# Experts' first layer of a hybrid block, two steps at a time, with the two low-weight products in the two halves of the rows

## The chip, the cores and the metric

The kernel runs on one core of a Trainium2 chip. The metric is the device time of one execution in microseconds; the kernel before took 3280.43 us (median of three runs, 3279.76 to 3285.6).

## The reference, cut to what matters

A batch of 16 images (192 channels, 32 by 32) goes through a convolutional attention block, a causal attention block over groups of tokens, and a layer of four experts. Only the experts matter here: each of the 16 x 1024 tokens is sent to its two best experts, and each expert is a two-layer network from 192 to 768 to 192.

```
scores = einsum('bsd,de->bse', x, gate_w) + gate_b
probs = softmax(scores); mask = the top 2 of 4; masked = probs*mask / sum
h = gelu(einsum('bsd,edh->ebsh', x, w1) + b1)      # 192 -> 768
y = einsum('ebsh,ehd->ebsd', h, w2) + b2           # 768 -> 192
out = einsum('bse,ebsd->bsd', masked, y)
```

## The kernel before

The convolution and the attention of the 16 images come first. Then comes the experts' stage, the only part that the change touches. The routed tokens lie sorted by expert in blocks of 512 tokens (`BANK`), 67 blocks in all (`NBLK`). Every block `r` is worked off in six steps `j` (`J`), one for each 128 of the 768 hidden channels, so that a step has a number `n = 6 r + j` and there are 402 steps (`NT`).

Numbers are kept as a rounded high part and a low part (what is missing), so that a product of two such numbers is hi*hi + hi*lo + lo*hi. The tokens of a block are transposed to 192 channels x 512 tokens. The first 128 channels are `X0` (high) and `X2` (low). The last 64 channels stand twice, in rows 0 to 63 and 64 to 127; `X1` holds their high part in rows 0 to 63 and their low part in rows 64 to 127. The weights of the first layer have four parts of 768 columns: 0 and 1 are high and low of the first 128 channels, 2 and 3 are high and low of the last 64 channels, each also twice, in both halves of the rows.

**The first layer, `up(n)`** is five products of 128x128 weights with 512 columns, added up in PSUM bank `n % 2`: X0 by parts 0 and 1, X2 by part 0, X1 by parts 2 and 3. Of the last one only rows 0 to 63 are needed.

**ScalarE** then takes the Gelu of that bank twice: into `g32`, and rounded into `g_hi`. VectorE's `low_part` takes their difference `g_lo`. These buffers hold two steps each.

**The second layer, `down(n)`** has eight products, four of `g_hi` with 384 columns (high and low weights side by side) and four of `g_lo` with 192 columns, added up over the six steps of a block in four of five accumulator banks (2 to 6). VectorE's `answer` adds the bias and writes the rows once a block is done.

**Bank 7 (`LATE`)** is shared. It takes the transposes of the next block's tokens (`x_transposes`, two halves of four), which ScalarE (`high_x`) and VectorE (`low_x`) copy out into the X buffers, and the transposes of finished output (`out_transposes`), in the 32 blocks that have such a unit. Its next use has to wait until the copies of the one before are done (`late_free`, which waits for `xT_lo` and `xT_hi`).

TensorE works in the order of its program. Before, it issues `up(n + 1)`, then transposes if the step has any (tokens at j = 1 and 3, output at j = 4 and 5), then `down(n)`. At the start of a block it loads the expert's number from `tab` into a register; `down(n)` for j = 0 is cut into two halves with `up(n + 2)` between them, since the accumulators of its second half are answered late. Every engine waits on semaphores for what it reads and for the buffers that it overwrites.

Of the kernel before, what the change touches and what calls it, by code (L numbers as in the profile page):

```python
# [5 lines left out]
F32 = mybir.dt.float32  # L6
F32R = mybir.dt.float32r
# [8 lines left out]
P = 128  # L16
BANK = 512


def hybrid_block_kernel(nc, x, ln_g, ln_b, conv_w, conv_bias_row, conv_taps, conv_bias, alpha_rows, w_f_t, b_f,  # L20
# [36 lines left out]
    NBLK = 2 * B * N // BANK + E - 1  # L57
    OPENED = 2 * N // BANK
    NT = NBLK * J
    W1L = HID  # L60
    WL = 4 * W1L + J * 2 * C
    BL = J + C
# [12 lines left out]
    with ExitStack() as ctx:  # L75
# [174 lines left out]
        X2 = [sb(f"X2_lo{n}", [P, BANK], F32R) for n in range(2)]  # L250
        xhat2_at.append(at("xhat2_1", [P, NC, C], F32, place[0]))
        assert place[0] + 4 * NC * C <= R + 12 * K
        place[0] = max(place[0], R + 22 * K)
        g32 = sb("g32", [P, 2, BANK])
        g_hi = sb("g_hi", [P, 2, BANK], F32R)
        g_lo = sb("g_lo", [P, 2, BANK], F32R)
        y_sb2 = [sb(f"y_rows{n}", [P, TPC, C]) for n in range(2)]
        got = [sb(f"got{n}", [P, TPC, 2, C]) for n in range(2)]
        tt_sb = [sb(f"tokens{n}", [P, TPC, C]) for n in range(2)]
        outs_a = [sb(f"outs_a{n}", [P, BANK]) for n in range(2)]  # L260
        outs_b = [sb(f"outs_b{n}", [CB, BANK]) for n in range(2)]
        assert base + place[0] <= nc.sbuf_usable_end, (base + place[0], nc.sbuf_usable_end)
        cur_early = at("cur_early", [P, 4 * W1L], F32R, place[0] - 2 * 4 * (BANK + BANK))
        assert place[0] - 2 * 4 * (BANK + BANK) + 4 * 4 * W1L <= A_END
        ctx.enter_context(nc.sbuf_tensor("whole_map", [P, max(A_END, place[0]) // 4], F32))
        ps = ctx.enter_context(nc.psum_tensor("ps", [P, 8 * BANK], F32))

# [638 lines left out]
        def _(dve):  # L906
# [519 lines left out]

            def low_part(n):
                dve.wait_ge(gelu_sb, n + 1)
                v.tensor_tensor(g_lo[:, n % 2, :], g32[:, n % 2, :], g_hi[:, n % 2, :].bitcast(F32),  # L1429
                                ALU.subtract).then_inc(lo_sb, 1)  # L1430

            def low_x(r, half):
                dve.wait_ge(xT_hi, 2 * r + half + 1)
                if half == 0:
                    v.tensor_tensor(X2[r % 2][:, :], bank(LATE), X0[r % 2][:, :].bitcast(F32), ALU.subtract
                                    ).then_inc(xT_lo, 1)
                else:
                    v.tensor_tensor(X1[r % 2][64:P, :], bank(LATE)[64:P, :], X1[r % 2][64:P, :].bitcast(F32),
                                    ALU.subtract).then_inc(xT_lo, 1)

            def answer(r, pair):
# [30 lines left out]
            low_x(0, 1)  # L1472
            for n in range(NT):
                r, j = n // J, n % J
                if j == 0 and r:
                    answer(r - 1, 0)
                low_part(n)
                if j == 0 and r:
                    answer(r - 1, 1)
                late_route(n)  # L1480
                if j in (2, 4) and r + 1 < NBLK:
                    low_x(r + 1, j // 4)
                if j == J - 1 and r + 1 in UNIT_OF:
                    for kk, a in TERMS[0:2]:
                        combine(UNIT_OF[r + 1], kk, a)
                if j in (1, 2, 3) and r in UNIT_OF:
                    for kk, a in TERMS[2 * j:2 * j + 2]:
                        combine(UNIT_OF[r], kk, a)
# [9 lines left out]
        def _(act):  # L1498
# [145 lines left out]
            def high_x(r, half):  # L1644
                act.wait_ge(xT_ps, 2 * r + half + 1)
                if r >= 2:
                    act.wait_ge(up_ps, J * (r - 1))
                a.activation((X0, X1)[half][r % 2][:, :], bank(LATE), ACT.Copy).then_inc(xT_hi, 1)

            def outputs(u, part):  # L1650
                act.wait_ge(outT_ps, 2 * u + part + 1)
# [8 lines left out]
            for n in range(NT):  # L1660
                r, j = n // J, n % J
                act.wait_ge(up_ps, n + 1)
                if j == 0:
                    act.wait_ge(bcur_sb, r + 1)
                if n >= 2:
                    wait_down(act, n - 2)
                    act.wait_ge(lo_sb, n - 1)
                b1 = bcur[r % 2][:, j:j + 1]
                a.activation(g32[:, n % 2, :], bank(n % 2), ACT.Gelu, bias=b1)  # L1669
                a.activation(g_hi[:, n % 2, :], bank(n % 2), ACT.Gelu, bias=b1).then_inc(gelu_sb, 1)  # L1670
                if j in (2, 4) and r + 1 < NBLK:
                    high_x(r + 1, j // 4)
                if j == 5 and r in UNIT_OF:
                    outputs(UNIT_OF[r], 0)
                if j == 0 and r - 1 in UNIT_OF:
                    outputs(UNIT_OF[r - 1], 1)
            if NBLK - 1 in UNIT_OF:
                outputs(UNIT_OF[NBLK - 1], 1)
# [7 lines left out]
        def _(pe):  # L1686
# [318 lines left out]
            def late_free(use):  # L2005

                n = LATE_USES.index(use)
                if not n:
                    return
                kind, idx, part = LATE_USES[n - 1]  # L2010
                if kind == "x":
                    pe.wait_ge(xT_lo, 2 * idx + part + 1)
                    pe.wait_ge(xT_hi, 2 * idx + part + 1)
                elif kind == "count":
                    pe.wait_ge(count_sb, B)
                else:
                    pe.wait_ge(outs_sb, 2 * idx + part + 1)
# [16 lines left out]
                                       ident[:, :])  # L2034
                last.then_inc(outT_ps, 1)

            def up(n):
                r, j = n // J, n % J
                if n >= 2:
                    pe.wait_ge(gelu_sb, n - 1)  # L2040
                if j == 0:
                    pe.wait_ge(cur_ld[r % 2], 16 * (r // 2 + 1))
                    pe.wait_ge(xT_hi, 2 * (r + 1))
                    pe.wait_ge(xT_lo, 2 * (r + 1))
                w = weights_of(r)
                x0, x1, x2 = X0[r % 2], X1[r % 2], X2[r % 2]
                for m, (act_part, part) in enumerate(((x0, 0), (x0, 1), (x2, 0), (x1, 2), (x1, 3))):
                    last = t.matmul(bank(n % 2), w[:, W1L * part + P * j:W1L * part + P * (j + 1)], act_part[:, :],  # L2048
                                    start=m == 0, stop=m == 4)
                last.then_inc(up_ps, 1)  # L2050

            def down(n, pairs, expert):

                r, j = n // J, n % J
                w2j = w_all[:, bass.ds(expert, 1), 4 * W1L + 2 * C * j:4 * W1L + 2 * C * (j + 1)].rearrange(
                    "p e f -> p (e f)")
                pe.wait_ge(gelu_sb, n + 1)
                for pair in pairs:
                    for tt in (2 * pair, 2 * pair + 1):
                        if j == 0:  # L2060
                            pos = TPC * r + tt - 5
                            if pos >= 0:
                                pe.wait_ge(yrow_sb, 2 * (pos // TPC) + pos % TPC // 2 + 1)
                        t.matmul(bank(acc_bank(r, tt))[:, 0:2 * C], g_hi[:, n % 2, P * tt:P * (tt + 1)], w2j,  # L2064
                                 start=j == 0, stop=False, skip_group_check=True)
                    if pair == 0:
                        pe.wait_ge(lo_sb, n + 1)
                    for tt in (2 * pair, 2 * pair + 1):
                        last = t.matmul(bank(acc_bank(r, tt))[:, 0:C], g_lo[:, n % 2, P * tt:P * (tt + 1)],  # L2069
                                        w2j[:, 0:C], start=False, stop=j == J - 1, skip_group_check=True)  # L2070
                    if j == J - 1:
                        last.then_inc(acc_ps, 1)
                    elif pair == 1:
                        last.then_inc(down_ps, 1)

            for half in range(2):
                x_transposes(0, half)
            up(0)
            for n in range(NT):
                r, j = n // J, n % J  # L2080
                begins = r > 0 and j == 0
                if r == FRONT and j == 0:
                    pe.wait_ge(table_sb, 1)
                if j == 0:
                    expert = pe.value_load(tab[0:1, expert_col(r):expert_col(r) + 1], min_val=0, max_val=E - 1)
                if n + 1 < NT and not (r > 0 and j == 1):
                    up(n + 1)
                if j in (1, 3) and r + 1 < NBLK:
                    x_transposes(r + 1, j // 3)
                if j in (4, 5) and r in UNIT_OF:  # L2090
                    out_transposes(UNIT_OF[r], j - 4)
                if begins:
                    down(n, [0], expert)
                    up(n + 2)
                    down(n, [1], expert)
                else:
                    down(n, [0, 1], expert)
                if n == 4:
                    counts(B - 1)
            for u in range(len(UNITS)):  # L2100
                if finish_block(u) >= NBLK:
                    for part in range(2):
# [55 lines left out]
```

## Time and profile before

| | |
|---|---|
| median of three runs | 3280.43 us |
| the profiled execution | 3286.35 us, with a span of 3284.4 us |
| experts' stage in it | 2207.5 to 3242.2 us, 1034.7 us |
| TensorE busy, whole span | 93% |
| TensorE busy in the experts' stage | 1024.55 us |
| granted TensorE clock, whole span | 0.988 of full speed |

PE stands for TensorE's products, PEld for its loads of weights, which run ahead of the products. Products overlap one another in the records, since each has a latency longer than the distance to the next; so the price of a product is read from the distance of starts, or from the chain of work, and not from its duration.

### The profile page before, as it was taken

To read this page: it belongs to the slowest core of one execution; us is meant where nothing else is said; L and a number is where in the kernel's file an instruction comes from. 1 tells how busy PE (TensorE), PEld (TensorE's weight loads), DVE (VectorE), ACT (ScalarE), POOL (GpSimd) and SP (SyncE) were. 2 spreads that over 40 slices of the span, in tenths; PEclk is the share of its full clock that TensorE was granted. 3 is DMA by queue.
4 is the path that set the end of the run, shared out by engine and by line. 5 is a ranking of instruction groups with operands and counts; after the bars stand their busy time and mean duration, and the time that the engine had idled before them with its cause. 6 is when DMAs were issued, how large, how long until landed. Compare 5 with 4: busy or idle time off the path is not lost.

```text
span 3284.4 us, 72525 instructions
## 1 busy us (share of the span) xinstructions
PE 3069.6 (93%) x26642; PEld 2351.2 (72%) x26642; DVE 2203.7 (67%) x5632; ACT 1870.8 (57%) x3996; POOL 877.6 (27%) x1142
## 2 busy tenths in 40 slices
PE   4999999999999999999999999989999999999995
PEld 1767667666666676766766667668888888888884
DVE  3777677677776777777767877665565555555553
ACT  0548466475574664745647548465555555555553
POOL 2112303313123032131331322352133233233233
PEclk9999999999999999999999999999999999999997
DMA  7446445464464554644545446345676677677673
GB/s 181 133 117 174 127 119 150 122 159 122 125 167 114 142 139 111 180 116 127 150 117 160 121 120 177 100 140 172 187 228 217 203 217 220 202 218 222 199 217 118
DMA packets 256517, 519.83 MB, mean 158 GB/s; under 512 B 70919, under 2 KB 161991, under 8 KB 246521
## 3 DMA queue, kind: packets, MB, share of 16 engines
q1 hardware_dynamic: 222878, 453.58, 49.3%
q0 software_dynamic: 29184, 59.81, 6.1%
q8 instruction: 217, 3.56, 0.5%
q10 hardware_dynamic: 4107, 1.81, 0.3%
q14 instruction: 131, 1.07, 0.1%
HBM read 242.82 MB, written 117.71 MB: 110 GB/s over the span
## 4 chain that ended last, share of the span: by engine, by line
PE 68%; DVE 13%; issue 10%; ACT 3%; POOL 3%; DMA 2%; SPq 1%; DVEq 0%; ACTq 0%; POOLq 0%
PE ps L2048 14%; PE ps L1859 9%; PE ps L2064 9%; PE ps L1847 5%; PE ps L1724 5%; PE ps L2069 5%; PE ps L1808 3%; PE ps L1881 3%; PE ps L1891 2%; PE ps L2024 2%; PE ps L1816 2%; ACT p_sb L1544 2%; DVE minus_max L1095 1%; PE ps L1899 1%; PE ps L2033 1%
## 5 line engine op out<-in xcount | busy, mean ns | idle before, releaser
L1095 DVE TENSOR_REDUCE minus_max<-ps 128x1 f32<-128x128 f32 (+7 forms) x768 | 571.7, 749 | 225.7 <-PE ps L1849 215.2
L1544 ACT ACTIVATE p_sb<-ps,minus_max 128x128 f32<-128x128 f32 (+7 forms) x768 | 570.2, 743 | 42.3 <-DVE minus_max L1095 38.9
L1859 PE MATMUL ps<-ident,p_sb 128*128 128x128 f32 x3456 | 532.8, 279 | 43.5 <-ACT p_sb L1544 15.3
L1429 DVE TENSOR_TENSOR g_lo<-g,g_hi 128x512 fp32r<-128x512 f32 x402 | 281.6, 701 | 362.4 <-ACT g_hi L1670 362.4
L1669 ACT ACTIVATE g<-ps,bcur 128x512 f32<-128x512 f32 x402 | 277.0, 689 | 432.8 <-PE ps L2048 427.5
L1558 ACT ACTIVATE PT<-ps 128x512 f32<-128x512 f32 (+3 forms) x768 | 397.3, 517 | 134.4 <-PE ps L1859 125.4
L1859 PEld LDWEIGHTS ps<-ident,p_sb 128*128 128x128 f32 x3456 | 371.5, 142 | 98.3 <-issue 35.9
L2064 PE MATMUL ps<-w_all,g_hi 128*128 x1608 | 436.5, 352 | 1.7 <-DVE y_rows L1453 1.6
L1847 PE MATMUL ps<-KS,QS 96*128 96x512 f32 (+3 forms) x1152 | 395.0, 402 | 22.6 <-ACT p_sb L1544 19.5
L1724 PE MATMUL ps<-ring,wconv 125*32 125x512 f32 (+1 forms) x3072 | 357.2, 603 | 15.8 <-DMA ring<-padded_scratch 15.8
L817 POOL DMA_INDIRECT routed_rows<-xhat,slot x256 | 254.6, 995 | 349.1 <-issue 346.5
L878 POOL DMA_INDIRECT got<-expert_rows,slot x256 | 258.4, 1009 | 326.1 <-issue 265.4
L765 POOL COPY inverse_wide<-inverse_sums 128x192 f32<-128x192 f32 x128 | 44.2, 346 | 1023.5 <-DVE inverse_sums L1116 1023.5
L2069 PE MATMUL ps<-w_all,g_lo 128*128 x1608 | 292.2, 263 | 0.3 <-DVE g_lo L1429 0.3
L2069 PEld LDWEIGHTS ps<-w_all,g_lo 128*128 128x128 f32 x1608 | 289.3, 188 | 3.0 <-DVE g_lo L1429 1.2
L2064 PEld LDWEIGHTS ps<-w_all,g_hi 128*128 128x128 f32 x1608 | 263.9, 191 | 26.6 <-DVE y_rows L1453 2.4
L1670 ACT ACTIVATE g_hi<-ps,bcur 128x512 fp32r<-128x512 f32 x402 | 273.7, 681 | 0.0
L2048 PE MATMUL ps<-X_hi,cur 128*128 128x512 f32 x780 | 255.6, 409 | 7.1 <-ACT g_hi L1670 4.9
L1847 PEld LDWEIGHTS ps<-KS,QS 96*128 96x128 f32 x1152 | 197.7, 196 | 71.3 <-ACT p_sb L1544 42.8
L2048 PE MATMUL ps<-X,cur 128*128 128x512 f32 x780 | 244.6, 395 | 0.0
L1724 PEld LDWEIGHTS ps<-ring,wconv 125*32 125x32 f32 (+1 forms) x3072 | 93.3, 110 | 207.5 <-issue 193.9
L1108 DVE COPY PT<-ps 128x128 f32<-128x128 f32 (+3 forms) x384 | 184.4, 480 | 68.4 <-PE ps L1859 68.3
(293 smaller groups left out, 5465.6 us busy)
## 6 DMA issues: line engine op xcount, KB each, us to landing
ring<-padded_scratch SPq DMA_DIRECT2D x576, 204.0 KB
cur<-w_all SPq DMA_DIRECT2D x65, 1536.0 KB, 7.1
routed_rows<-zero_rows SPq DMA_DIRECT2D x67, 384.0 KB, 5.1
xgt<-routed_rows SPq DMA_DIRECT2D x67, 384.0 KB, 4.1
expert_rows<-y_rows SPq DMA_DIRECT2D x67, 384.0 KB, 3.3
padded_scratch<-xpad SPq DMA_DIRECT2D x32, 435.0 KB, 3.6
x_sb<-x SPq DMA_DIRECT2D x16, 768.0 KB, 5.5
KS<-QKh SPq DMA_DIRECT2D x128, 96.0 KB
```

What stands on the lines that cost most here:

```text
L1095: v.tensor_reduce(nmx[:, qc, h:h + 1], score_place(n), AX, ALU.max, negate=True).then_inc(mx_sb, 1)
L1429: v.tensor_tensor(g_lo[:, n % 2, :], g32[:, n % 2, :], g_hi[:, n % 2, :].bitcast(F32), ALU.subtract).then_inc(lo_sb, 1)
L1544: a.activation(p_sb[n % NP][:, 0:P * (qc + 1)], score_place(n), ACT.Exp, bias=nmx[:, qc, h:h + 1], accum_out=ls[:, qc, h:h + 1]).then_inc( ...
L1558: a.activation(PT[h][:, k0:k0 + nb, :], bank(pass_bank(t))[:, 0:P * nb].rearrange("p (k q) -> p k q", q=P), ACT.Copy).then_inc(PT_act, 1)
L1669: a.activation(g32[:, n % 2, :], bank(n % 2), ACT.Gelu, bias=b1)
L1670: a.activation(g_hi[:, n % 2, :], bank(n % 2), ACT.Gelu, bias=b1).then_inc(gelu_sb, 1)
L1724: last = t.matmul(bank(2 * (r % 2) + nh)[W * j:W * (j + 1), :], wconv[s][0:KROWS[s], h, c0:c0 + W], rhs, start=s == 0, stop=s == 1, skip_g ...
L1847: t.matmul(o[:, k0:k0 + keys], QS[0:96, qc // TPC, h, P * (qc % TPC):P * (qc % TPC + 1)], KS[0:96, h, k0:k0 + keys], start=True, stop=k0 + ...
L1859: last = t.transpose(bank(pass_bank(piece))[:, P * k:P * (k + 1)], p_sb[n % NP][:, P * (k0 + k):P * (k0 + k + 1)], ident[:, :])
L2048: last = t.matmul(bank(n % 2), w[:, W1L * part + P * j:W1L * part + P * (j + 1)], act_part[:, :], start=m == 0, stop=m == 4)
L2064: t.matmul(bank(acc_bank(r, tt))[:, 0:2 * C], g_hi[:, n % 2, P * tt:P * (tt + 1)], w2j, start=j == 0, stop=False, skip_group_check=True)
L2069: last = t.matmul(bank(acc_bank(r, tt))[:, 0:C], g_lo[:, n % 2, P * tt:P * (tt + 1)], w2j[:, 0:C], start=False, stop=j == J - 1, skip_grou ...
```

## The change

`up(n)` becomes `up_pair(p)`, for the steps 2p and 2p + 1. Each step still has its four products of 128 rows (X0 by parts 0 and 1, X2 by part 0, X1 by part 2), in banks 0 and 1. The two products with part 3 now use 64 rows each and stand last: the first step's in rows 0 to 63 with `X1`, the second's in rows 64 to 127 with a new buffer `X3`, which holds the high part of the last 64 channels in its lower rows. So each of the 201 pairs has ten products, eight of 128 rows and two of 64.

`X3` is written by ScalarE with a copy of all 128 rows, and a further copy of 64 rows fills rows 0 to 63 of `X1`; `high_x` of the second half thus has two copies. `g_hi` and `g_lo` hold three steps (`GS`). TensorE's order is, for an even step n: `up_pair(n/2 + 1)`, then `down(n)`, then `down(n + 1)`. Token transposes stand behind the `down` of j = 0 and of j = 1, output transposes behind that of j = 3 and of j = 5. `high_x` and `low_x` come at j = 2 and 3, and `answer`'s two halves at j = 0 and 1. The halved `down` at the start of a block is gone. The rest of the diff places buffers.

```
-                dve.wait_ge(xT_hi, 2 * r + half + 1)
+                dve.wait_ge(xT_hi, 3 * r + half + 1)
...
-                    v.tensor_tensor(X1[r % 2][64:P, :], bank(LATE)[64:P, :], X1[r % 2][64:P, :].bitcast(F32),
+                    v.tensor_tensor(X1[r % 2][64:P, :], bank(LATE)[64:P, :], X3[r % 2][64:P, :].bitcast(F32),
...
-                if j == 0 and r:
-                    answer(r - 1, 0)
                 low_part(n)
-                if j == 0 and r:
-                    answer(r - 1, 1)
+                if j in (0, 1) and r:
+                    answer(r - 1, j)
                 late_route(n)
-                if j in (2, 4) and r + 1 < NBLK:
-                    low_x(r + 1, j // 4)
+                if j in (2, 3) and r + 1 < NBLK:
+                    low_x(r + 1, j - 2)
...
-                a.activation((X0, X1)[half][r % 2][:, :], bank(LATE), ACT.Copy).then_inc(xT_hi, 1)
+                a.activation((X0, X3)[half][r % 2][:, :], bank(LATE), ACT.Copy).then_inc(xT_hi, 1)
+                if half:
+                    a.activation(X1[r % 2][0:CB, :], bank(LATE)[0:CB, :], ACT.Copy).then_inc(xT_hi, 1)
...
+                if n >= GS:
+                    wait_down(act, n - GS)
                 if n >= 2:
-                    wait_down(act, n - 2)
                     act.wait_ge(lo_sb, n - 1)
...
-                if j in (2, 4) and r + 1 < NBLK:
-                    high_x(r + 1, j // 4)
+                if j in (2, 3) and r + 1 < NBLK:
+                    high_x(r + 1, j - 2)
...
+            def up_pair(p):
+                r, j = 2 * p // J, 2 * p % J
+                w = weights_of(r)
+                x0, x1, x2, x3 = X0[r % 2], X1[r % 2], X2[r % 2], X3[r % 2]
...
+                for q in range(2):
+                    if p:
+                        pe.wait_ge(gelu_sb, 2 * p + q - 1)
+                    for m, (act_part, part) in enumerate(((x0, 0), (x0, 1), (x2, 0), (x1, 2))):
+                        if (j, q, m) == (0, 0, 3):
+                            pe.wait_ge(xT_hi, 3 * (r + 1))
+                            pe.wait_ge(xT_lo, 2 * (r + 1))
+                        t.matmul(bank(q), w[:, W1L * part + P * (j + q):W1L * part + P * (j + q + 1)], act_part[:, :],
+                                 start=m == 0, stop=False, skip_group_check=True)
+                for q, (rows, x1_hi) in enumerate(((slice(0, CB), x1), (slice(CB, P), x3))):
+                    t.matmul(bank(q), w[rows, W1L * 3 + P * (j + q):W1L * 3 + P * (j + q + 1)], x1_hi[rows, :],
+                             start=False, stop=True, skip_group_check=True).then_inc(up_ps, 1)
...
             for n in range(NT):
                 r, j = n // J, n % J
-                begins = r > 0 and j == 0
+                if j % 2 == 0 and n + 2 < NT:
+                    up_pair(n // 2 + 1)
                 if r == FRONT and j == 0:
                     pe.wait_ge(table_sb, 1)
                 if j == 0:
                     expert = pe.value_load(tab[0:1, expert_col(r):expert_col(r) + 1], min_val=0, max_val=E - 1)
-                if n + 1 < NT and not (r > 0 and j == 1):
-                    up(n + 1)
-                if j in (1, 3) and r + 1 < NBLK:
-                    x_transposes(r + 1, j // 3)
-                if j in (4, 5) and r in UNIT_OF:
-                    out_transposes(UNIT_OF[r], j - 4)
-                if begins:
-                    down(n, [0], expert)
-                    up(n + 2)
-                    down(n, [1], expert)
-                else:
-                    down(n, [0, 1], expert)
+                down(n, [0, 1], expert)
+                if j in (0, 1) and r + 1 < NBLK:
+                    x_transposes(r + 1, j)
                 if n == 4:
                     counts(B - 1)
+                if j in (3, 5) and r in UNIT_OF:
+                    out_transposes(UNIT_OF[r], (j - 3) // 2)
```

## Rows read from the trace of the kernel before

**Rows 1.** The page: busy time by engine, and the chain that ended last.
```profile
PE 3069.6 (93%) x26642; PEld 2351.2 (72%) x26642; DVE 2203.7 (67%) x5632; ACT 1870.8 (57%) x3996; POOL 877.6 (27%) x1142
...
PE 68%; DVE 13%; issue 10%; ACT 3%; POOL 3%; DMA 2%; SPq 1%; DVEq 0%; ACTq 0%; POOLq 0%
```

**Rows 2.** Windows: the experts' stage; busy us (instructions) by engine, granted clock, DMA.
```profile
core 0: us, PE busy (x) PEld busy (x) DVE busy (x) ACT busy (x) POOL busy (x), PEclk, DMA share, GB/s
...
2207.50:3242.20 1034.70, 1024.55 (x5982) 912.80 (x5983) 599.45 (x1369) 601.90 (x995) 287.22 (x321) 1.00 0.68 207
```

**Rows 3.** Groups by line from 2207 us on: busy us, mean ns, idle before.
```profile
L1669 ACT ACTIVATE g<-ps,bcur 128x512 f32<-128x512 f32 x402 | 277.0, 689 | 432.8 <-PE ps L2048 427.5 <-PE ps L2069 5.1
```

**Rows 4.** Chain of work from 2600 to 2605 us: start, us, what.
```profile
2600.78 0.44 PE ps L2024 x4
...
2602.33 1.18 PE ps L2048 x5
2603.51 0.35 PE ps L2064 x2
2603.86 0.20 PE ps L2069 x2
2604.06 0.37 PE ps L2064 x2
2604.43 0.20 PE ps L2069 x2
```

**Rows 5.** Timeline of the same step: start us, us, engine, line.
```profile
2602.89 0.63 PE L2048 MATMUL ps<-X,cur 128*128 128x512 f32 x2
...
2603.55 0.69 ACT L1669 ACTIVATE g<-ps,bcur 128x512 f32<-128x512 f32 x1 [0.93 <-PE ps L2048]
...
2604.14 0.68 ACT L1670 ACTIVATE g_hi<-ps,bcur 128x512 fp32r<-128x512 f32 x1
```

**Rows 6.** Timeline at 132 us: a product of 64 rows between products of more.
```profile
132.21 0.50 PE L1908 MATMUL ps<-wproj_a,aT 128*128 128x196 f32 x2
...
132.64 0.29 PEld L1909 LDWEIGHTS ps<-wproj_b,aT 64*128 64x128 f32 x2 [0.23 <-issue]
132.64 0.60 PE L1909 MATMUL ps<-wproj_b,aT 64*128 64x196 f32 x2
...
133.16 0.19 PEld L1847 LDWEIGHTS ps<-KS,QS 96*128 96x128 f32 x1 [0.23 <-issue]
133.16 0.44 PE L1847 MATMUL ps<-KS,QS 96*128 96x384 f32 x1
```

**Rows 7.** Timeline at 139 us: the same lines with 128 rows.
```profile
139.66 0.36 PEld L1909 LDWEIGHTS ps<-wproj_b,aT 128*128 128x128 f32 x2
...
139.82 0.49 PE L1909 MATMUL ps<-wproj_b,aT 128*128 128x196 f32 x2
```

**Rows 8.** Groups by line and shape, whole span: line 1909 in its two shapes.
```profile
L1909 PE MATMUL ps<-wproj_b,aT 128*128 128x196 f32 x224 | 55.7, 331 | 0.0
...
L1909 PE MATMUL ps<-wproj_b,aT 64*128 64x196 f32 x32 | 9.5, 378 | 0.0
```

**Rows 9.** Timeline at 208 us: convolution, four products of 32 columns of weights.
```profile
208.64 0.13 PEld L1724 LDWEIGHTS ps<-ring,wconv 100*32 100x32 f32 x4 [0.30 <-issue]
...
209.07 0.13 PEld L1724 LDWEIGHTS ps<-ring,wconv 100*32 100x32 f32 x4 [0.30 <-issue]
```

**Rows 10.** Timeline at 2203 us: block 0's token transposes, with nothing between them.
```profile
2203.34 0.66 PE L2024 MATMUL ps<-ident,xgt 128*128 128x128 f32 x4 [0.45 <-DVE t_sb L1135]
...
2204.04 0.60 ACT L1648 ACTIVATE X_hi<-ps 128x512 fp32r<-128x512 f32 x1 [2.59 <-PE ps L2024]
...
2204.67 0.69 DVE L1435 TENSOR_TENSOR X_lo<-ps,X_hi 128x512 fp32r<-128x512 f32 x1 [0.56 <-ACT X_hi L1648]
...
2205.41 0.66 PE L2024 MATMUL ps<-ident,xgt 128*128 128x128 f32 x4 [1.41 <-DVE X_lo L1435]
```

**Rows 11.** Waits from 2207.5 us on: us in total, times, longest.
```profile
PEld ps L2033 <- DVE X L1438: 14.8, 29, 0.6
...
PEld ps L2048 <- ACT g_hi L1670: 8.6, 21, 0.5
```

More of the change, by code:

```diff
@@ L59, in hybrid_block_kernel @@
     NT = NBLK * J
+    GS = 3
     W1L = HID
@@ L252, in hybrid_block_kernel @@
         assert place[0] + 4 * NC * C <= R + 12 * K
+        X3 = [at(f"X3_hi{n}", [P, BANK], F32R, R + 12 * K + 2 * K * n) for n in range(2)]
         place[0] = max(place[0], R + 22 * K)
         g32 = sb("g32", [P, 2, BANK])
-        g_hi = sb("g_hi", [P, 2, BANK], F32R)
-        g_lo = sb("g_lo", [P, 2, BANK], F32R)
+        g_hi = sb("g_hi", [P, GS, BANK], F32R)
+        g_lo = sb("g_lo", [P, GS, BANK], F32R)
         y_sb2 = [sb(f"y_rows{n}", [P, TPC, C]) for n in range(2)]
+        got_at = place[0]
         got = [sb(f"got{n}", [P, TPC, 2, C]) for n in range(2)]
@@ L262, in hybrid_block_kernel @@
         assert base + place[0] <= nc.sbuf_usable_end, (base + place[0], nc.sbuf_usable_end)
-        cur_early = at("cur_early", [P, 4 * W1L], F32R, place[0] - 2 * 4 * (BANK + BANK))
-        assert place[0] - 2 * 4 * (BANK + BANK) + 4 * 4 * W1L <= A_END
+        cur_early = at("cur_early", [P, 4 * W1L], F32R, R + 52 * K)
+        assert got_at <= R + 52 * K and R + 52 * K + 4 * 4 * W1L <= place[0]
         ctx.enter_context(nc.sbuf_tensor("whole_map", [P, max(A_END, place[0]) // 4], F32))
@@ L1428, in low_part @@
                 dve.wait_ge(gelu_sb, n + 1)
-                v.tensor_tensor(g_lo[:, n % 2, :], g32[:, n % 2, :], g_hi[:, n % 2, :].bitcast(F32),
+                v.tensor_tensor(g_lo[:, n % GS, :], g32[:, n % 2, :], g_hi[:, n % GS, :].bitcast(F32),
                                 ALU.subtract).then_inc(lo_sb, 1)
             def low_x(r, half):
-                dve.wait_ge(xT_hi, 2 * r + half + 1)
+                dve.wait_ge(xT_hi, 3 * r + half + 1)
                 if half == 0:
@@ L1669, in _ @@
                 a.activation(g32[:, n % 2, :], bank(n % 2), ACT.Gelu, bias=b1)
-                a.activation(g_hi[:, n % 2, :], bank(n % 2), ACT.Gelu, bias=b1).then_inc(gelu_sb, 1)
-                if j in (2, 4) and r + 1 < NBLK:
-                    high_x(r + 1, j // 4)
+                a.activation(g_hi[:, n % GS, :], bank(n % 2), ACT.Gelu, bias=b1).then_inc(gelu_sb, 1)
+                if j in (2, 3) and r + 1 < NBLK:
+                    high_x(r + 1, j - 2)
                 if j == 5 and r in UNIT_OF:
                     outputs(UNIT_OF[r], 0)
-                if j == 0 and r - 1 in UNIT_OF:
+                if j == 1 and r - 1 in UNIT_OF:
                     outputs(UNIT_OF[r - 1], 1)
@@ L2012, in late_free @@
                     pe.wait_ge(xT_lo, 2 * idx + part + 1)
-                    pe.wait_ge(xT_hi, 2 * idx + part + 1)
+                    pe.wait_ge(xT_hi, 3 * idx + 2 * part + 1)
                 elif kind == "count":
@@ L2035, in out_transposes @@
                 last.then_inc(outT_ps, 1)
[L2037 to L2040, printed above, removed]
+            def up_pair(p):
+                r, j = 2 * p // J, 2 * p % J
+                w = weights_of(r)
+                x0, x1, x2, x3 = X0[r % 2], X1[r % 2], X2[r % 2], X3[r % 2]
                 if j == 0:
                     pe.wait_ge(cur_ld[r % 2], 16 * (r // 2 + 1))
[L2043 to L2050, printed above, removed]
+                    pe.wait_ge(xT_hi, 3 * r + 1)
+                    pe.wait_ge(xT_lo, 2 * r + 1)
+                for q in range(2):
[10 more added lines that the diff above has]
+                             start=False, stop=True, skip_group_check=True).then_inc(up_ps, 1)
             def down(n, pairs, expert):
@@ L2063, in down @@
                                 pe.wait_ge(yrow_sb, 2 * (pos // TPC) + pos % TPC // 2 + 1)
-                        t.matmul(bank(acc_bank(r, tt))[:, 0:2 * C], g_hi[:, n % 2, P * tt:P * (tt + 1)], w2j,
+                        t.matmul(bank(acc_bank(r, tt))[:, 0:2 * C], g_hi[:, n % GS, P * tt:P * (tt + 1)], w2j,
                                  start=j == 0, stop=False, skip_group_check=True)
@@ L2068, in down @@
                     for tt in (2 * pair, 2 * pair + 1):
-                        last = t.matmul(bank(acc_bank(r, tt))[:, 0:C], g_lo[:, n % 2, P * tt:P * (tt + 1)],
+                        last = t.matmul(bank(acc_bank(r, tt))[:, 0:C], g_lo[:, n % GS, P * tt:P * (tt + 1)],
                                         w2j[:, 0:C], start=False, stop=j == J - 1, skip_group_check=True)
@@ L2077, in _ @@
                 x_transposes(0, half)
-            up(0)
+            up_pair(0)
             for n in range(NT):
                 r, j = n // J, n % J
-                begins = r > 0 and j == 0
+                if j % 2 == 0 and n + 2 < NT:
+                    up_pair(n // 2 + 1)
                 if r == FRONT and j == 0:
```

## The prediction

> **What bounds the kernel now.** I read the page first. TensorE is busy for 93% of the span and carries 68% of the chain that ended last [rows 1]. The windows then show that in the experts' stage it is busier still, 1024.55 of 1034.7 us at the full granted clock of 2.4 GHz, with ScalarE at 602 us and VectorE at 599 us [rows 2]. ScalarE's Gelu waits for the first layer's products for 427.5 us in all [rows 3]. So in this stage TensorE sets the end: what the change adds to or takes from TensorE's own time, or puts before it as a wait, is the change of the whole time. The stage ends near the span's end, and what follows it is not touched.
>
> The chain of work gives the price of TensorE's parts, as distances between products and not as their overlapping durations [rows 4]. The five products of one step's first layer take 1.18 us, 0.235 us each. The second layer takes 0.35 + 0.20 + 0.37 + 0.20 = 1.12 us. Four transposes take 0.44 us. A plain step is 2.30 us, and 402 of them with the transposes nearly fill the stage, so there is little idle time to hide anything in.
>
> **The change, part by part.**
>
> *The two 64-row products.* Before, a pair of steps has two products with part 3, 2 x 0.235 = 0.47 us. If the two halves of the array work side by side, one product's time is left, 0.235 us, and a pair saves 0.235 us. No row of before shows two products in different halves of the rows. The nearest are the convolution's, four products in different columns of the array: one group of four starts 0.43 us after the other, and its four loads lie within 0.13 us [rows 9]. Line 1909's product of 196 columns follows its neighbour by 0.49 - 0.33 = 0.16 us [rows 7, 8], which for the 512 columns of the convolution would be 0.16 x 512/196 = 0.42 us (an estimate); so four cost there what one costs. I take side by side; the other end, one after the other, costs 0.235 us more for each pair.
>
> *Going into 64 rows and back.* This is the dear part, and before shows it, once for each image. With 128 rows, line 1909's load of weights starts 0.16 us ahead of its product, beside the product before it [rows 7]. With 64 rows the load waits: the last product of line 1908 starts at 132.21 + 0.50 - 0.33 = 132.38 us, and the load only at 132.64, after 0.23 us of idle time, 0.07 us before that product ends [rows 6]. That is 0.26 us from start to start where 0.16 was usual, so 0.10 us is lost. The load then stands in the open: the two products of the 64-row shape last 378 ns in the mean against 331 [rows 8], which is 2 x 47 = 94 ns on the first of them. Going in thus costs 0.10 + 0.09 = 0.19 us. Going back looks the same: the second 64-row product starts at 132.64 + 0.60 - 0.33 = 132.91, and line 1847's load comes at 133.16, again after 0.23 us idle [rows 6]; 0.25 us less 0.16, and the open load's 0.1, are 0.19 us. The experts' products of 512 columns last 0.63 - 0.235 = 0.395 us [rows 5] and follow at 0.235; if the next load starts 0.07 us before the end, each change of shape loses 0.395 - 0.07 - 0.235 = 0.09 us, near the 0.10 above, so I carry the price over. A pair goes in and comes back once: 0.38 us. With the 0.235 us that one product's time leaves, that is 0.615 us against 0.47, or +0.145 us for a pair and +29 us for the 201 pairs. The bounds are -47 us (no price for changing the shape) and +76 us (the price, and one after the other).
>
> The Trainium skill, TensorEngine Tiling (Array Packing), section Tiling Modes, says that changing the tiling mode, not only the tile, drains TensorE. It names the drain alone; by it without the load in the open, a pair would pay 2 x 0.10 us, come to 0.435 us and save 7 us over the 201 pairs. The row shows the drain and the load behind it, so I keep the row.
>
> *The second half of the token transposes.* Before, two steps lay between the halves; now only `down(1)` does. Both use bank 7, so the second half waits for ScalarE's copy and VectorE's subtraction of the first. Block 0 shows this chain with nothing else on it: the transposes start at 2203.34, the copy at 2204.04, the subtraction at 2204.67, the next transposes at 2205.41, 2.07 us in all [rows 10]. TensorE now covers 0.44 us of transposes and 1.12 us of `down(1)`. So 0.51 us stays open in each of 66 blocks: +34 us. That the copy stands behind the Gelu of j = 2 on ScalarE adds nothing: this Gelu starts as the pair ends, its two activations take some 1.2 us [rows 5], and the transposes end 1.12 + 0.66 us after it. Behind the waiting transposes on TensorE's queue are `up_pair(4, 5)` and all that follows, so nothing fills the hole. Bounds: 0 if something covers it, +74 us if ScalarE stands one activation (0.6 us) late.
>
> *What is taken away.* At a block's start TensorE loads the expert's number between `down(5)` and `up(1)`, and the next weights come late, 21 times for 8.6 us, put down to the Gelu [rows 11]. Now eight or more products stand queued before `down(0)`, which alone needs the number. The output transposes waited at j = 4 for VectorE's subtraction of the tokens' second half, 29 times for 14.8 us of weight loads [rows 11]; less the 0.235 us by which a load runs ahead, 0.51 - 0.235 = 0.275 us each is lost to the products, 8 us. They come now behind `down(3)`, more than four us after that subtraction. Together -17 us; at worst 0, if the load of the number finds no cover.
>
> *What I cost at nothing.* The two banks now turn over by pairs. From the last product of a pair ScalarE needs 3 x 0.59 + 0.68 = 2.45 us for four activations [rows 5]; TensorE has two `down`, 2.24 us, and four products on the first bank, 0.94 us, before it overwrites the second. Some 0.5 us are spare after the latencies; each 0.1 us beyond them would cost 20 us over 201 pairs. The added copy is 66 x at most 0.6 us = 40 us on ScalarE; it falls into its wait for the pair of j = 4 and 5, and would cost those 40 us without that cover. The third buffers, and `answer` moved to two steps, are covered by the 435 us in which VectorE is idle in the stage [rows 2]. Of what is queued behind a wait, SP's store of a finished block and POOL's copy of the biases come about one step later; both are needed a block later, six steps on. The token loads on SP are released earlier, as both transposes stand earlier.
>
> **The sum** is +29 + 34 - 17 = +46 us. The profiled execution of 3286.35 us would become 3332 us (span 3330); its 3286.35 is above the median of 3280.43 by 6 us, with the same work, so I add the sum to the median: **3326 us**.
>
> **The rivals.**
>
> *Faster: the shape changes at no price* (chance 0.13). In both halves the loads are taken early, as with 128 rows [rows 7]: -47 + 34 - 17 = -30 us, 3250 us. It decides below 0.075 us for a change of shape: there a pair saves 0.47 - 0.235 - 2 x 0.075 = 0.085 us, and 201 pairs save the 17 us by which the new wait outweighs those taken away. Against it speak the 32 products of 64 rows, two for each image [rows 8]; for it, that these products come in one pass where line 1909 has two. The Trainium skill, TensorE: Matmul & The Clock Gate, Part 3, section Measured speedup vs the span model, would have it so: a pack lasts one product plus some 4 ns for each further tile. No run here shows that for rows, and rows 6 speak against the part that it leaves out.
>
> *Drain without the open load* (0.08): 201 x (0.235 + 2 x 0.10 - 0.47) = -7 us, and -7 + 34 - 17 = +10 us, 3290 us.
>
> *Not side by side* (0.12): 29 + 47 + 34 - 17 = +93 us, 3373 us. The 64-row products would each stream alone; rows 9 speak against it for columns.
>
> *The transposes' wait is covered* (0.08): 29 - 17 = +12 us, 3292 us. No work stands in the order that could do so.
>
> *The forecast* has 0.55, with a range of its own of 3312 to 3345 us (shape changes of 0.15 to 0.22 us, a wait of 0.45 to 0.6 us). 0.04 is left for others, most of them slower, such as banks that turn over too slowly.
>
> **The range** leaves out the faster case and the slowest part of the rest: 3285 to 3374 us. A change under 0.2%, 6.6 us, can't be told from none. Faster takes the first rival and a little of the others: 0.14; same: 0.08; slower: 0.78.
>
> **What would show it.** In the profile after, the 64-row loads of the first layer should have idle time before them and the load of the next `down` too, some 0.2 us each; the two 64-row products should start within 0.01 us of one another; the token transposes should show about 0.5 us of wait on VectorE's X_lo in each block, 66 times; the waits of rows 11 should be gone. The experts' stage should be 1081 us long with TensorE less busy in it. The prediction is wrong if the weights for 64 rows are loaded beside the products of 128, if the two products are 0.2 us apart, or if Gelu of the second bank becomes TensorE's wait.

## The result, and the profile after

The changed kernel takes 3328.8 us (median of four runs, 3322.9 to 3332.18); the kernel before took 3282.47 us on the same chip. The ratio is 1.0131, with a 95% interval of 1.0114 to 1.0148. The forecast was 3326 us.

The page shows TensorE as the bound as before, with the same share, and a lower share for its loads of weights.

```profile
PE 3095.2 (93%) x26642; PEld 2300.3 (69%) x26642; DVE 2209.2 (67%) x5632; ACT 1916.6 (58%) x4063; POOL 872.8 (26%) x1142
...
PE 67%; DVE 13%; issue 10%; ACT 4%; POOL 2%; DMA 2%; SPq 1%; DVEq 0%; ACTq 0%; POOLq 0%
```

What lies ahead of the experts varies by some 9 us between profiled executions, so I measure the stage by itself, from the first product of the first layer to the start of the last product of the second. The groups by line show both (duration min/median/max in ns, first and last start in us); the first two rows are of the kernel before, the last two of the one after.

```profile
L2048 PE MATMUL ps<-X_hi,cur x780: 387/412/763, 2207.6 to 3240.4; 128*128 128x512 f32 x195
...
L2069 PE MATMUL ps<-w_all,g_lo x1608: 249/267/358, 2212.1 to 3244.8; 128*128 x179
```

```profile
L2057 PE MATMUL ps<-X_hi,cur x780: 387/393/795, 2198.4 to 3275.2; 128*128 128x512 f32 x195
...
L2080 PE MATMUL ps<-w_all,g_lo x1608: 249/267/281, 2209.7 to 3281.4; 128*128 x179
```

From 2207.6 to 3244.8 us are 1037.2 us, from 2198.4 to 3281.4 are 1083.0: the stage grew by 45.8 us, which is the whole of the result. TensorE is busy for 1059.96 of 1083.30 us, 97.8% against 99.0% before [rows 2]. The windows below (the first is of before, the others of after) show the granted clock: it was full (1.00, 2.4 GHz) in nearly all of the stage, but lower at its start, behind the waits between block 0's transposes [rows 10]: 0.68 in the mean of the first 4.6 us before, 0.55 in that of the first 11.3 us after, near the lower level (1.2 GHz).

```profile
core 0: us, PE busy (x) PEld busy (x) DVE busy (x) ACT busy (x) POOL busy (x), PEclk, DMA share, GB/s
2207.50:2212.10 4.60, 4.46 (x12) 3.09 (x12) 0.72 (x2) 2.54 (x5) 0.00 (x0) 0.68 1.13 400
```

```profile
2198.40:2209.70 11.30, 9.39 (x23) 5.83 (x23) 5.88 (x26) 5.59 (x10) 0.00 (x0) 0.55 0.80 286
2209.70:3281.70 1072.00, 1050.57 (x5975) 864.78 (x5975) 600.39 (x1351) 644.54 (x1056) 281.02 (x321) 1.00 0.65 197
sum 1083.30, PE 1059.96 PEld 870.61 DVE 606.26 ACT 650.13 POOL 281.02; mean PE 529.98 PEld 435.31 DVE 303.13 ACT 325.07 POOL 140.51
```

Up to the first product of `g_lo` (the first start in the rows of lines 2069 and 2080 above) the stage takes 4.5 us before and 11.3 after, once in an execution, since twenty products of the first layer stand ahead of it instead of ten. In the seven profiles of kernels with the order by pairs this stretch varies from 7.4 to 12.1 us. So a stage length from one profile is good to some 3 us (an estimate).

The timeline shows the change of shape in a pair after. The last product of 128 rows starts at 2605.62 us, the load for 64 rows only at 2605.94, after 0.37 us without a load. The two products then start together and last 0.49 and 0.50 us, and the load for `down` waits again.

```profile
2605.62 0.39 PE L2057 MATMUL ps<-X,cur 128*128 128x512 f32 x1
2605.94 0.18 PEld L2060 LDWEIGHTS ps<-X,cur 64*128 64x128 f32 x1 [0.37 <-issue]
2605.95 0.49 PE L2060 MATMUL ps<-X,cur 64*128 64x512 f32 x1
2605.95 0.18 PEld L2060 LDWEIGHTS ps<-X_hi,cur 64*128 64x128 f32 x1
2605.95 0.50 PE L2060 MATMUL ps<-X_hi,cur 64*128 64x512 f32 x1
...
2606.37 0.30 PEld L2075 LDWEIGHTS ps<-w_all,g_hi 128*128 128x128 f32 x2 [0.24 <-issue]
```

The chain of work gives the price of that pair, and behind it the new wait between the two halves of the token transposes (line 2028).

```profile
2606.01 0.43 PE ps L2060 x2
2606.45 0.55 PE ps L2075 x2
2606.99 0.20 PE ps L2080 x2
...
2608.91 1.88 PE ps L2057 x8
2610.79 0.43 PE ps L2060
...
2612.54 0.45 PE ps L2028 x4
2612.99 0.02 issue
2613.02 0.61 ACT X_hi L1649
2613.62 0.02 issue
2613.65 0.70 DVE X_lo L1438
2614.35 0.04 issue
2614.39 0.66 PE ps L2028 x4
```

From one pair's 64-row products to the next pair's are 2610.79 - 2606.01 = 4.78 us, where two plain steps took 2 x 2.30 = 4.60 us [rows 4]. The eight products of 128 rows cost 0.235 us each, as before. The two of 64 rows take 0.43 us together instead of 0.47, and the first two of `down` take 0.55 us instead of 0.35: the pair gained nothing to speak of where it should have saved, and paid behind it.

The waits of TensorE's loads after (us in total, times, longest) are the two changes of shape, and the transposes that wait for VectorE's X_lo.

```profile
PEld ps L2060 <- issue: 74.8, 201, 0.7
PEld ps L2075 <- issue: 49.1, 200, 0.4
PEld ps L2028 <- DVE X_lo L1438: 31.0, 66, 1.0
```

The two waits of [rows 11] are gone. Gelu (line 1673 now) still waits for TensorE's products, for 359.0 us in all against 432.8 [rows 3], so TensorE still sets the pace.

```profile
L1673 ACT ACTIVATE g<-ps,bcur 128x512 f32<-128x512 f32 x402 | 276.6, 688 | 359.0 <-PE ps L2060 342.0 <-DVE g_lo L1432 2.7
```

### The profile page after: what moved, and what is told of

It reads as the page before. It is cut to its first block, busy times and chain, and to the rows that moved or that the text cites. A ratio compares the mean times of both kernels' runs of the same rounds, so it can differ in the third digit from the quotient of the medians.

```text
span 3321.0 us, 72594 instructions
## 1 busy us (share of the span) xinstructions
PE 3095.2 (93%) x26642; PEld 2300.3 (69%) x26642; DVE 2209.2 (67%) x5632; ACT 1916.6 (58%) x4063; POOL 872.8 (26%) x1142
## 4 chain that ended last, share of the span: by engine, by line
PE 67%; DVE 13%; issue 10%; ACT 4%; POOL 2%; DMA 2%; SPq 1%; DVEq 0%; ACTq 0%; POOLq 0%
PE ps L2057 11%; PE ps L1863 9%; PE ps L2075 9%; PE ps L1728 5%; PE ps L1851 5%; PE ps L2080 4%; PE ps L1812 3%; PE ps L1885 3%; PE ps L2060 3%; PE ps L2028 2%; PE ps L1820 2%; PE ps L1895 2%; ACT p_sb L1545 2%; DVE X_lo L1438 1%; DVE minus_max L1098 1%
## 5 line engine op out<-in xcount | busy, mean ns | idle before, releaser
L1673 ACT ACTIVATE g<-ps,bcur 128x512 f32<-128x512 f32 x402 | 276.6, 688 | 359.0 <-PE ps L2060 342.0
L2075 PE MATMUL ps<-w_all,g_hi 128*128 x1608 | 452.2, 362 | 1.6 <-DVE y_rows L1456 1.6
L2075 PEld LDWEIGHTS ps<-w_all,g_hi 128*128 128x128 f32 x1608 | 242.9, 191 | 51.2 <-issue 49.1
L1853 PE MATMUL ps<-mask_rows_q,ident_bf 128*128 128x128 bf16 x768 | 176.3, 232 | 0.0
```

Source lines behind the costliest of these rows:

```text
L2075: t.matmul(bank(acc_bank(r, tt))[:, 0:2 * C], g_hi[:, n % GS, P * tt:P * (tt + 1)], w2j, start=j == 0, stop=False, skip_group_check=True)
```

## The experiments

Theory A is that of the prediction: two changes of shape for a pair cost more than the two products save side by side, the second half of the token transposes waits, and two old waits go. Theory B: the shape costs nothing, and the order by pairs, with two banks turned over together, is what costs. Stage lengths are from one profile of each kernel, taken as above. Ratios are to the kernel before, timed together with each kernel, with 95% intervals.

| kernel | median us | ratio | stage us |
|---|---|---|---|
| before | 3282.47 | 1 | 1037.2 |
| after | 3328.8 | 1.0131 [1.0114, 1.0148] | 1083.0 |
| 128 rows again | 3291.18 | 1.0023 [1.0013, 1.0034] | 1047.5 |
| transposes apart | 3296.77 | 1.0040 [1.0026, 1.0055] | 1051.8 |
| both of these | 3264.24 | 0.9946 [0.9930, 0.9961] | 1015.6 |
| both products in one half | 3372.58 | 1.0272 [1.0257, 1.0287] | 1128.7 |
| 64-row products apart | 3449.31 | 1.0506 [1.0490, 1.0522] | 1200.7 |
| two buffers | 3473.65 | 1.0568 [1.0551, 1.0585] | 1224.7 |
| before, number loaded later | 3277.09 | 0.9969 [0.9955, 0.9982] | 1030.1 |
| before, both waits taken away | 3263.77 | 0.9934 [0.9919, 0.9948] | 1019.4 |

**128 rows again.** Only the shape of the two products with part 3 is undone.

```
-for q, (rows, x1_hi) in enumerate(((slice(0, CB), x1), (slice(CB, P), x3))):
-    t.matmul(bank(q), w[rows, ...part 3 of j + q...], x1_hi[rows, :],
+for q in range(2):
+    t.matmul(bank(q), w[:, ...part 3 of j + q...], x1[:, :],
```

> The new order and buffers stay; the two products with part 3 have 128 rows again, as before the change. Theory A (the price of the change of shape, in and out of 64 rows): a pair loses its two changes of shape and gains one product back, 0.47 us instead of 0.62 to 0.64, so 29 to 35 us less than the changed kernel, 3294 to 3300 us; no idle time before the loads. Theory B (the order by pairs costs, the shape is free): 0.235 us more for each of 201 pairs, 3376 us.

The stage is 35.5 us shorter than after, 0.177 us for each of 201 pairs (from the first product of `g_lo` on it is 32.9 us, and by the medians 37.6), and the loads of lines 2060 and 2075 no longer wait for the shape. In the chain the two products now take 0.47 us and `down` begins with 0.35.

```profile
2605.50 0.47 PE ps L2060 x2
2605.97 0.35 PE ps L2075 x2
```

Theory B, which had this kernel slower than after, falls.

**Transposes apart.** The first half of the token transposes moves ahead of `down(0)`.

```
+if j == 0 and r + 1 < NBLK:
+    x_transposes(r + 1, 0)
 down(n, [0, 1], expert)
-if j in (0, 1) and r + 1 < NBLK:
-    x_transposes(r + 1, j)
+if j == 1 and r + 1 < NBLK:
+    x_transposes(r + 1, 1)
```

> The first half of the token transposes stands ahead of down(0), so that both downs lie between the halves; all else as changed. Theory A (the open chain of copy and subtraction, 0.48 to 0.51 us in each of 66 blocks): 30 to 34 us less than the changed kernel, 3295 to 3299 us, and the wait on X_lo gone or below 0.1 us. Theory B (the wait only takes the place of another one, of the bank's Gelu): 3329 us, with TensorE waiting elsewhere.

31.2 us less than after, 0.47 us for each of 66 blocks. The wait on X_lo is left in two blocks (row 2), and the changes of shape still stand (row 1): the wait went and no other took its place.

```profile
PEld ps L2060 <- issue: 74.5, 201, 0.7
...
PEld ps L2028 <- DVE X_lo L1438: 3.1, 2, 1.6
```

**Both of these.**

> Both edits: 128 rows and the transposes apart. Theory A: the two prices add up and what is taken away stays, so 3329 - 35 - 32 = 3262 us, some 17 to 20 us below the kernel before. Theory B: no faster than the kernel before, 3282 us or more.

The stage is 67.4 us shorter than after, where the two single edits make 35.5 + 31.2 = 66.7: the two prices add up. It is 21.6 us shorter than the stage before, and the kernel beats the one before by 0.54%. So the order by pairs does not cost; it comes with a gain that the two prices outweighed.

**Both products in one half.** Both read rows 0 to 63.

```
-enumerate(((slice(0, CB), x1), (slice(CB, P), x3)))
+enumerate(((slice(0, CB), x1), (slice(0, CB), x1)))
```

> Both 64-row products read rows 0 to 63 (the same numbers there), so that they can't work side by side, with the same two changes of shape. Theory A (side by side saves one product's time): 0.235 us more in each of 201 pairs, 3376 us, and 0.23 us between their starts. Rival (starts 3 ns apart in the records without a saving): 3329 us.

45.7 us more than after, 0.227 us for a pair: this is what working side by side saves, since the two changes of shape stay. The records start 0.35 us apart and not the expected 0.23; the last section says why.

**64-row products apart.** Each stands behind its own step's four, so a pair changes the shape four times.

```
 for q in range(2):
     ...the four products of 128 rows of step j + q...
+    rows, x1_hi = ((slice(0, CB), x1), (slice(CB, P), x3))[q]
+    t.matmul(bank(q), w[rows, ...part 3 of j + q...], x1_hi[rows, :], ...)
-for q, (rows, x1_hi) in enumerate(...): ...
```

> Each 64-row product stands right behind its own step's four products, so that a pair changes the shape four times and no two 64-row products run side by side. Theory A (0.19 us for each change): 0.235 + 2 x 0.19 = 0.615 us more for a pair, 201 of them 124 us, 3453 us. Rival (the price is one drain for a pair, or the order by pairs): only the lost side by side, 47 us, 3376 us.

117.7 us more than after. Less the 45.7 us of the lost side by side, 72.0 us are left for two more changes in each of 201 pairs: 0.179 us each. The loads of the first layer now wait for the shape in all three places, going in 402 times and going back 200 + 200 times.

```profile
PEld ps L2060 <- issue: 147.5, 402, 0.4
PEld ps L2075 <- issue: 48.9, 200, 0.2
PEld ps L2057 <- issue: 48.1, 200, 0.2
```

**Two buffers.** `GS = 2` instead of 3.

> The changed kernel with two buffers for split activations instead of three. The prediction costed the third buffer at nothing and said that it is hidden. If the banks' turn-over needs it, Gelu of the first bank starts 1.3 us later and the second bank's is ready some 0.5 to 0.6 us too late in the pairs that no transposes follow: 50 to 115 us more, 3380 to 3445 us. If it does nothing: 3329 us.

141.7 us more than after, beyond the range that I gave. The wait for the bank's Gelu lies in the 50 to 115 us (row 2, 74.9 us), but in all 201 pairs and not only in those that no transposes follow. I had left out what stands behind the Gelu of j = 2, which with two buffers waits for `down(0)`: the token copy on ScalarE and, behind `g_lo`, the subtraction on VectorE. The wait on X_lo grew from 31.0 to 90.6 us (row 1). The chain of work of one block (last two rows) has `g_lo` end just as the subtraction begins.

```profile
PEld ps L2028 <- DVE X_lo L1438: 90.6, 67, 1.6
PEld ps L2057 <- ACT g_hi L1674: 74.9, 201, 1.7
```

```profile
2623.36 0.69 DVE g_lo L1432
2624.05 0.61 DVE X_lo L1438
```

**Before, with the expert's number loaded behind `up(n + 1)`.** The `if j == 0: expert = pe.value_load(...)` moves two lines down, nothing else.

> The kernel before, with the expert's number loaded behind up(n + 1) instead of ahead of it. Theory A (this load, and not the Gelu that the profile names, makes the 21 waits): 8 to 9 us less than before, 0.997 of it, and the waits gone. Rival (the Gelu is late): no change, 1.000.

7.1 us less in the stage, 0.9969 in time. The wait put down to the Gelu in [rows 11] is gone, though the Gelu was not touched: the name in that row was wrong, it was the load of the number, which takes 1.24 us (median of 67) on TensorE's own queue. The wait for VectorE's answers grew from 2.4 to 7.0 us, 4.1 of them at once (row 2), and takes a part of it back.

```profile
PEld ps L2033 <- DVE X L1438: 14.7, 29, 0.6
PEld ps L2064 <- DVE y_rows L1453: 7.0, 3, 4.1
```

**Before, with both waits taken away.** As above, and the output transposes go behind their step's `down`.

```
+down(...)   # or its two halves with up(n + 2) between them
 if j in (4, 5) and r in UNIT_OF:
     out_transposes(UNIT_OF[r], j - 4)
-down(...)
```

> As the one before, and the output transposes behind their step's down instead of ahead of it: 17 us less than before by the prediction's third term, 0.995 of it, with both waits gone. If the order by pairs was needed to take them away: 1.000 to 0.997.

17.8 us less in the stage, 0.9934 in time. Both waits are gone without any of the change. This kernel and the one with both edits beat the kernel before, by 0.66% and 0.54%; their intervals overlap, so neither is shown to be the faster.

## Why the prediction was right

The time came out by the forecast's own mechanism, and each term was measured by itself. That the sum of +46 us is met to within 1 us (3328.8 - 3282.47 = 46.3) is in part luck: the first term was some 4 to 9 us too low, and the other two came out below the forecast, by some 3 us and by 1 to 5 us.

*The changes of shape* were +29 us in the sum and are +35.5 us (33 to 38 by the three measures): 0.177 us for a pair instead of 0.145. The price of one change was carried over from line 1909 at 0.19 us [rows 6, 7, 8] and is 0.179 us. The profile after shows both of its parts: the idle time before the load, and a product that begins behind an open load and so lasts 0.50 us instead of 0.39. What was sized too low is the rest of the pair. The sum gave the 64-row products 0.235 us plus two changes, 0.615 us; by the chain the pair is 0.18 us longer, so they cost 0.65 us with all that follows from them. With 2 x 0.179 us for the changes and 0.235 us for the products side by side, some 0.06 us of that has no place (an estimate); where it is lost I did not separate.

*Side by side* was taken from the convolution's columns [rows 9] and holds for rows: 0.227 us saved for a pair, 45.7 us in all, where 47 were expected. The rival of a serial pair, 3373 us, is what the kernel with both in one half takes, 3372.58.

*The wait of the transposes* was +34 us and is +31.2 us. Block 0's chain of 2.07 us [rows 10] was 2614.39 - 2612.38 = 2.01 us in the timeline of a later block, where TensorE covers the same 0.44 + 1.12 us of it.

*The waits taken away* were -17 us. By difference they are 45.8 - 35.5 - 31.2 = -20.9 us, and by the time of the kernel with both edits (0.54%) some -18 us. Taken away alone, in the order of before, they give -17.8 us in the stage and some -22 us in the time (0.66%). These don't differ by more than single profiles do.

*What I costed at nothing* held: apart from the transposes' wait for X_lo, no bank, no copy and no answer shows up among the waits of the stage after with more than 2.1 us. The prediction didn't look at the start of the stage, which is 6.8 us longer to the first product of `g_lo`; ten of the products in it stood later before, so only a part of this is lost, and no run separates it. The third buffer is not a detail: without it the same order loses 142 us.

The faster rival fell with its only condition: the loads for the other shape are not taken early, where a product comes in one pass (here) no more than where it comes in two (line 1909). The drain alone, which is what the Trainium skill, TensorEngine Tiling (Array Packing), section Tiling Modes, names, would have made 3290 us; the runs show drain and open load.

## What to carry to other kernels

Count the changes of shape before packing small products into the array: here each cost about as much as three quarters of the product it was to save, so going in and coming back must be shared by enough products. An estimate: a pair lost 0.177 us although side by side saved 0.227, so a pack had to save more than their sum, 0.404 us, or the time of some 1.7 products of 0.235 us. Price such a change from a place in the same trace where the shape already changes, even if it occurs once in an image. When a use of a shared bank is moved, follow the whole chain of who empties it, and put enough of the busy engine's work between the two uses; that was worth 31 us here, and a wait like it, of the output transposes, sat in the kernel before.

## What the runs showed of the hardware

Two 64-row products in different halves of the rows started within 0.01 us of each other, loads included. Two in the same half followed one another, as the kernel with both products in one half shows:

```profile
2604.58 0.50 PE L2060 MATMUL ps<-X,cur 64*128 64x512 f32 x1
2604.69 0.19 PEld L2060 LDWEIGHTS ps<-X,cur 64*128 64x128 f32 x1
```

```profile
2604.93 0.39 PE L2060 MATMUL ps<-X,cur 64*128 64x512 f32 x1
```

The second product starts 0.35 us after the first. The first's record is 0.11 us longer than the second's (0.50 against 0.39), as it begins with its open load; without that, 0.24 us are left, near the 0.235 of products of 128 rows and the 0.227 by which the pair is longer. The second's load stands 0.24 us ahead of its product, during the first product, though both use the same half. So within one shape the load hid here as it does with 128 rows; only the first load behind a change of shape stands open.

A wait that the profile puts down to an engine can be a register load on the waiting engine's own queue: 21 waits for "Gelu" went when only the load of the expert's number moved.
